# Third layer of a four-layer convolution kernel: the 3x3 filter on two rows at once with four products instead of six

**Profile.** The page is one execution under the profiler, slowest core; times in us unless marked ns, Lnnn a source line. Parts: engine busy times, 40 slices in busy tenths (PEclk is TensorE's granted clock), DMA queues, the critical chain, the costliest instruction groups (busy, mean ns, idle before and its releaser), DMA issues. The chain is left out here.

```text
span 13864.8 us, 314775 instructions
## 1 busy us (share of the span) xinstructions
PE 13296.2 (96%) x130266; PEld 9296.9 (67%) x130266; DVE 6964.2 (50%) x15422; ACT 5451.2 (39%) x11157; POOL 2040.2 (15%) x1508
## 2 busy tenths in 40 slices
PE   7999999999899989999999999999998999999998
PEld 6877444677677765666666666666665877787877
DVE  0001777333345444444444444444445777777777
ACT  0000111211133333444444444444444676666676
POOL 0000222000000540000000000000001444333443
PEclk9999999999999999999999999999999999999999
DMA  4333665946655875444444454444443222222222
GB/s 128 134 131 109 160 161 153 163 93 135 127 154 154 215 192 56 59 56 55 58 59 55 56 58 58 55 56 58 58 55 65 51 52 53 53 52 51 53 51 48
DMA packets 2314183, 1243.88 MB, mean 90 GB/s; under 512 B 1860697, under 2 KB 2226768, under 8 KB 2233444
## 3 DMA queue, kind: packets, MB, share of 16 engines
q1 hardware_dynamic: 2045700, 1121.51, 41.8%
q10 hardware_dynamic: 267232, 104.65, 3.2%
HBM read 642.39 MB, written 450.74 MB: 79 GB/s over the span
## 5 line engine op out<-in xcount | busy, mean ns | idle before, releaser
L1526 PE MATMUL l_c<-l_wa,l_xa 128*128 128x288 f32 x12288 | 3204.9, 411 | 5.6 <-issue 5.1
L1526 PEld LDWEIGHTS l_c<-l_wa,l_xa 128*128 128x128 f32 x12288 | 2254.2, 190 | 900.1 <-issue 212.1
L1607 ACT ACTIVATE l_qkv<-l_c 128x288 f32<-128x288 f32 x2048 | 728.8, 408 | 2362.8 <-PE l_c L1530 2362.8
L1693 DVE TENSOR_TENSOR l_z<-l_f,l_ks 94x384 f32<-94x384 f32 x1024 | 566.5, 553 | 2170.5 <-ACT l_ks L1612 2170.5
L1281 PE MATMUL l1h_ps<-l1h_ring,l1h_w 96*96 96x256 f32 x6120 | 1326.6, 379 | 50.6 <-ACT l1h_ring L1229 46.9
L1052 PE MATMUL l1v_ps<-l1v_rows,l1v_w 96*96 96x256 f32 x6120 | 1326.0, 378 | 32.1 <-ACT l1v_rows L1025 32.1
L1996 PEld LDWEIGHTS l_e<-k_ident,l_turn 128*112 128x112 f32 x9900 | 1084.3, 134 | 258.4 <-issue 130.4
L1281 PEld LDWEIGHTS l1h_ps<-l1h_ring,l1h_w 96*96 96x96 f32 x6120 | 998.7, 163 | 378.4 <-issue 47.3
L1996 PE MATMUL l_e<-k_ident,l_turn 128*112 128x128 f32 x9900 | 1162.6, 276 | 92.5 <-DVE l_out L2158 86.4
L1052 PEld LDWEIGHTS l1v_ps<-l1v_rows,l1v_w 96*96 96x96 f32 x6120 | 990.5, 162 | 367.2 <-issue 31.1
L2079 ACT ACTIVATE l_spread<-l_e 112x512 f32<-112x512 f32 (+1 forms) x1584 | 860.5, 569 | 730.6 <-PE l_e L1996 709.9
(11 more groups left out here) (231 smaller groups left out, 18716.4 us busy)
## 6 DMA issues: line engine op xcount, KB each, us to landing
l0a_x<-x_px_dram SPq DMA_DIRECT2D x128, 1176.0 KB, 5.2
l0b_x<-x_in_dram SPq DMA_DIRECT2D x128, 493.8 KB
l_xa<-x_dram SPq DMA_DIRECT2D x1280, 48.0 KB, 4.0
l_xb<-l_xa SPq DMA_DIRECT2D x768, 72.0 KB
l_x<-x3p_dram SPq DMA_DIRECT2D x132, 384.0 KB
l_out<-x_dram SPq DMA_DIRECT2D x528, 96.0 KB
out_dram<-l_out SPq DMA_DIRECT2D x132, 384.0 KB
x_dram<-l0b_out ACTq DMA_DIRECT2D x256, 193.5 KB, 3.1
```

Of the source, the lines that this page charges most:

```text
L1526: nc.tensor.matmul(bank[h][:, 0:OUTC], xa[:, k, row * PW + h * 128 + dx:row * PW + h * 128 + dx + 128], wa[:, b, dx, :], start=(dx == 0), ...
L1607: nc.scalar.activation(qkv[:, j % 4, m, :], bank[m % 2][:, 0:OUTC], ACT.Copy).then_inc(conv_out, 1)
```

**Starting point.**

| what | value |
|---|---|
| time, median of 3 runs | 13860.85 us (13852.76 to 13888.82) |
| the profiled execution: its time, its span | 13866.59 us, 13864.8 us |
| busy over the whole span | PE 13296.2 us (96%), DVE 6964.2 (50%), ACT 5451.2 (39%), POOL 2040.2 (15%) |
| busy in 7000 to 9000 us, inside the third layer | PE 2000.00 us, DVE 911.24, ACT 833.93, POOL 49.93 |
| granted TensorE clock in 7000 to 9000 us | 1.00 of full speed |
| mean busy share of the 16 DMA engines in 7000 to 9000 us | 0.48 |

**Reference program.**

```python
# --- layer 2 (conv_preact), counted from 0: x = x + _L2_conv_ref(_gn(x), ...)
def _L2_conv_ref(x, w_hidden, b_hidden, w_dw, b_dw, gamma, beta, w_out, b_out):
    B, C, H, W = x.shape                                       # 4, 48, 256, 256
    C6, C2 = (C * 6, C * 2)                                    # 288, 96
    hidden = _conv2d(x, w_hidden, b_hidden)                    # 1x1, 48 -> 288
    qkv = _conv2d(hidden, w_dw, b_dw, groups=C6, padding='SAME')   # 3x3, depthwise
    q, k, v = jnp.split(qkv, 3, axis=1)
    # q, k in patches of 8x8:
    out = jnp.fft.irfft2(jnp.fft.rfft2(q_patch) * jnp.fft.rfft2(k_patch), s=(8, 8))
    mu, var = jnp.mean(out, axis=1), jnp.var(out, axis=1)      # over the 96 channels
    normed = (out - mu) / jnp.sqrt(var + EPS) * gamma + beta
    return _conv2d(v * normed, w_out, b_out)                   # 1x1, 96 -> 48
```

**Modification.** Two neighbouring rows of the output are computed together. From the four input rows d0 to d3 that they need, GpSimd makes four combinations (d0 - d2, d1 + d2, d2 - d1, d1 - d3), two pairs of rows at a time; each combination goes through one product over 128 partitions and one over 20, into a PSUM bank of its own (m0 to m3). One output row is m0 + m1 + m2, the other is m1 - m2 - m3. ScalarE copies m1 and m2 out, VectorE makes m0 + m1 and m3 - m1, and GpSimd adds m2 to both. The second row comes out with its sign turned: in the product of the spectra of q and k that cancels, and for v a negated copy of the output weights turns it back. The normalised patches, the turned pixels and the projection now share banks: `iv` is one bank instead of two, and `tp` takes the place of `tr` and `pr`. The loads keep their number; the copies between partitions are laid out anew.

```diff
 # GpSimd
+            def transform(n, half, i):
+                pool.wait_ge(shifted[n % NR], 48 + 48 * (n // NR))
+                if n >= 2:
+                    pool.wait_ge(conv_done, 16 * (2 * (n - 2) + half + 1))
+                ...
+                nc.gpsimd.tensor_tensor(
+                    pix[:, n % 2, i, half * HALF:(half + 1) * HALF].rearrange("p (r w) -> p r w", w=PW),
+                    in0, in1, op).then_inc(pix_out, 1)
+            def add_second(p, j, g):
+                pool.wait_ge(m2_out, 4 * p + g + 1)
+                pool.wait_ge(m0_out, 4 * p + g + 1)
+                pool.wait_ge(m3_out, 4 * p + g + 1)
+                q = qkv[:, j % 4, 2 * g:2 * g + 2, :]
+                nc.gpsimd.tensor_tensor(q, q, copies[:, g % 2, 1:2, :].broadcast_to([128, 2, OUTC]), ALU.add)\
+                    .then_inc(qkv_out, 1)
+            for p in range(TOTAL + 2):
+                for g in range(4):
+                    if p < TOTAL - 2:
+                        transform(p // 2 + 1, p % 2, g)
+                    if p < TOTAL:
+                        add_second(p, p % PAIRS, g)
+                if p % 2 == 1 and p >= 3:
+                    cut_block((p - 3) // 2)
 # SyncE
+            def copy_left(n, half):
+                sp.wait_ge(pix_out, 8 * n + 4 * (half + 1))
+                ...
+                for i in range(4):
+                    sp.dma_start(left[32 * i:32 * i + 16, n % 2, first:end - 1],
+                                 pix[HI + 32:HI + C, n % 2, i, first + 1:end]).then_inc(left_in[n % 2][half], 16)
+                    sp.dma_start(left[32 * i + 16:32 * i + 20, n % 2, first:end],
+                                 D["k_within"][i, :, ...]).then_inc(left_in[n % 2][half], 16)
+            for n in range(N):
+                if n + 3 < N:
+                    load(n + 3)
+                if n + 2 < N:
+                    shift_columns(n + 2)
+                if n + 1 < N:
+                    copy_left(n + 1, 0)
+                if n >= 1:
+                    store(n - 1)
+                if n + 1 < N:
+                    copy_left(n + 1, 1)
 # TensorE
-            def filters(p, j, b, r):
-                ...
-                for h in range(2):
-                    pe.wait_ge(conv_out, 8 * p + (2 * r + h + 1))
-                    for dx in range(3):
-                        nc.tensor.matmul(bank[h][:, 0:OUTC], xa[:, k, row * PW + h * 128 + dx:row * PW + h * 128 + dx + 128],
-                                         wa[:, b, dx, :], start=(dx == 0), stop=False)
-                for h in range(2):
-                    part = slice(h * HI, h * HI + TAIL)
-                    nc.tensor.matmul(bank[h][:, 0:OUTC], xb[part, k % 2, row, :], wb[part, b, :], start=False, stop=True)\
-                        .then_inc(conv_done, 1)
+            def filters(p, b, g):
+                ...
+                if g == 0:
+                    pe.wait_ge(left_in[k][half], 128 + 128 * (n // 2))
+                bank = (m0, m1, m2, m3)
+                freed = (m0_out, m1_out, m2_out, m3_out)
+                def centre(i):
+                    return nc.tensor.matmul(bank[i][:, 0:OUTC], pix[:, k, i, first:first + 128], wa[:, b, i, :],
+                                            start=(i != 3), stop=(i == 3))
+                def rest(i):
+                    rows = slice(32 * i, 32 * i + 20)
+                    return nc.tensor.matmul(bank[i][:, 0:OUTC], left[rows, k, first:first + 128], wb[rows, b, :],
+                                            start=(i == 3), stop=(i != 3))
+                for i in (1, 2, 0):
+                    if 4 * p + g > 0:
+                        pe.wait_ge(freed[i], 4 * p + g)
+                    centre(i)
+                if 4 * p + g > 0:
+                    pe.wait_ge(freed[3], 4 * p + g)
+                for i in (1, 2, 0):
+                    rest(i).then_inc(conv_done, 1)
+                rest(3)
+                centre(3).then_inc(conv_done, 1)
             def spectrum(q, j, r):
-                pe.wait_ge(conv_out, 2 + 8 * q + 2 * r + 2)
+                pe.wait_ge(qkv_out, 4 * q + r + 1)
 # ScalarE
-            def read_conv(p, j, m):
-                ...
-                nc.scalar.activation(qkv[:, j % 4, m, :], bank[m % 2][:, 0:OUTC], ACT.Copy).then_inc(conv_out, 1)
+            def read_conv(p, g):
+                ...
+                nc.scalar.activation(copies[:, g % 2, 0, :], m1[:, 0:OUTC], ACT.Copy).then_inc(m1_out, 1)
+                ...
+                nc.scalar.activation(copies[:, g % 2, 1, :], m2[:, 0:OUTC], ACT.Copy).then_inc(m2_out, 1)
 # VectorE; add_first(p, j, g) is called four times in a turn
+            def add_first(p, j, g):
+                n = 4 * p + g
+                dve.wait_ge(m1_out, n + 1)
+                dve.wait_ge(conv_done, 4 * n + 3)
+                dve.wait_ge(t_out, 2 * p + 2)
+                nc.vector.tensor_tensor(qkv[:, j % 4, 2 * g, :], m0[:, 0:OUTC], copies[:, g % 2, 0, :], ALU.add)\
+                    .then_inc(m0_out, 1)
+                dve.wait_ge(conv_done, 4 * n + 4)
+                nc.vector.tensor_tensor(qkv[:, j % 4, 2 * g + 1, :], m3[:, 0:OUTC], copies[:, g % 2, 0, :], ALU.subtract)\
+                    .then_inc(m3_out, 1)
```

More of the change, by code:

```diff
@@ L59, in window_rows @@
 def window_rows():
[L61 to L66, removed]
+    a = [(ch, 0, None) for ch in range(C)] + [(ch, 2, None) for ch in range(16)]
+    a += [(ch, 1, None) for ch in range(C)] + [(16 + ch, 2, None) for ch in range(16)]
+    b = []
+    for i in range(4):
+        b += [(32 + ch, 2, i) for ch in range(16)] + [(C, dx, i) for dx in range(3)]
+        b += [(None, None, None)] * (32 - 19)
+    return a + b
 def l3_channels():
@@ L142, in shape_constants @@
         col[s, max(0, 1 - s):W + 1 - s] = 1
-    inside = np.zeros((5, H, PW), np.float32)
-    inside[0, 1:] = col[0]
+    image = np.zeros((3, H + 2, PW), np.float32)
     for s in range(3):
-        inside[1 + s, :H - 1] = col[s]
-    inside[4] = col[0]
-    c["k_inside"] = inside
+        image[s, 1:H + 1] = col[s]
+    first, second, third, fourth = (image[:, k:k + H:2] for k in range(4))
+    within = np.zeros((4, 4, H // 2, PW), np.float32)
+    for i, part in enumerate((first - third, second + third, third - second, second - fourth)):
+        within[i, 0:3] = part
+    within[1, 3] = 1
+    c["k_within"] = within.reshape(4, 4, H // 2 * PW)
+    gk = np.zeros((128, 3), np.float32)
+    for i, g in enumerate(((1, 0, 0), (0.5, 0.5, 0.5), (0.5, -0.5, 0.5), (0, 0, 1))):
+        gk[32 * i:32 * i + 32] = g
+    c["k_gk"] = gk
     f = np.zeros((64, 64), np.float32)
@@ L228, in lay_out @@
     w = i["L2_conv_w_dw"][:, 0]
[L229 to L235, removed]
+    dwa, dwb, bdw = (np.zeros(n, np.float32) for n in ((128, 3, C6), (128, 3, C6), (128, C6)))
+    for p, (ch, dx, _) in enumerate(window_rows()):
+        if ch is not None:
+            (dwa if p < 128 else dwb)[p % 128] = w[:, :, dx].T
+    bdw[32 + 19] = i["L2_conv_b_dw"]
     d["l2_dwa"], d["l2_dwb"], d["l2_bdw"] = dwa, dwb, bdw
@@ L1329, in stage_l2 @@
     OUTC = 6 * C
[L1330 to L1336, removed]
+    N = B * NBLK
+    RP = R // 2
+    ROWS = R + 2
+    RUN = RP * PW
+    HALF = RUN // 2
+    PAIRS = 8
+    TOTAL = N * 2
     PX = 64
     BLKS = 8
+    NR, NX = 3, 3
     with nc.cleanup_on_exit(), ExitStack() as ctx:
@@ L1347, in sem, with before_qkv @@
             return nc.alloc_semaphore(f"l2_{name}")
[L1348 to L1353, removed]
+        raw, pix, left = sb("raw", [128, NR, ROWS * PW]), sb("pix", [128, 2, 4, RUN]), sb("left", [128, 2, RUN])
+        mid = sb("mid", [128, NX, RP * W])
+        wa, wb = sb("wa", [128, B, 4, OUTC]), sb("wb", [128, B, OUTC])
+        qkv = sb("qkv", [128, 4, BLKS, OUTC])
+        early = qkv[:].rearrange("p k n o -> p (k n o)")
+        used = [0]
+        def before_qkv(parts, width):
+            used[0] += width
+            return early[0:parts, used[0] - width:used[0]]
+        win, bdw, gk = before_qkv(C + 1, OUTC), before_qkv(128, OUTC), sb("gk", [128, 3])
+        dwa, dwb, ga, gl = (before_qkv(128, n * OUTC).rearrange("p (t o) -> p t o", o=OUTC) for n in (3, 3, 4, 3))
+        e1, e2 = before_qkv(C + 1, 256), before_qkv(C + 1, 256)
+        tmp, lb = (before_qkv(C + 1, B * 256).rearrange("p (b n) -> p b n", n=256) for _ in range(2))
         a, cinv = sb("a", [128, C2]), sb("cinv", [SLOTS, PX])
-        gb, bout, wout, eps = sb("gb", [128, 2, 4, C2]), sb("bout", [128, 1]), sb("wout", [C2, 64]), sb("eps", [128, 1])
-        qkv = sb("qkv", [128, 4, BLKS, OUTC])
+        gb, bout, wout, eps = sb("gb", [128, 2, 4, C2]), sb("bout", [128, 1]), sb("wout", [C2, 2, 64]), sb("eps", [128, 1])
+        copies = sb("copies", [128, 2, 2, OUTC])
         ks, z = sb("ks", [SLOTS, 2, 2, 2, C2]), sb("z", [SLOTS, 2, 2, 4, C2])
@@ L1361, in stage_l2 @@
         tt = sb("tt", [C2, 2, 2, 512])
-        out = sb("out", [HI + C, 2, R // 2, W])
+        out = sb("out", [HI + C, 2, RP, W])
```

(133 more changed lines are left out.)

122 lines of the change are left out of this document (63 added, 59 removed).

**After the run.** Change in run time: -4.2%.

| | before | after |
|---|---|---|
| time, median of 4 runs each | 13856.81 us (13852.42 to 13888.82) | 13283.41 us (13280.52 to 13286.46) |
| ratio after to before, 95% interval | | 0.9581 [0.9565, 0.9598] |

The change makes the kernel 573 us faster. The forecast was 12990 us, 867 us faster: the direction and the cause hold, the size was 293 us too large.

The account below looks back on a forecast made before the run. TensorE was taken to bound the third layer: turns fall from 20.9 to 17.5 us, 3.4 us less, times 256 is 870 us, with some 10 us of preparation coming back, giving 12990 us, range 12820 to 13400 us.

Parts of the forecast that it names:

- What bounds the third layer: Third layer: TensorE sets the pace, busy for all 2000 us read; a turn takes 20.9 us, 256 turns 5360 us.
- the filter group at 2.8 us: TensorE, each of four groups a turn: 8 wide passes 2.1 us plus narrow passes 0.7 us, instead of 3.70 us.
- the concern that those of 20 rows would not overlap: TensorE's narrow passes cost 0.26 us each, 2.1 us a group; turn 22.9 us, time about 14370 us; slower 0.06.
- the other work: TensorE's work in a turn outside the four filter groups: 6.1 us, which stays.
- the 0.2 us allowed for waits: Third layer, each turn: 0.2 us allowed for waits, making 17.3 us into 17.5 us.
- The other engines: Per turn VectorE rises from 9.5 to 13.1 us, ScalarE stays at 8.7, GpSimd takes 11; all fit into 17.3 us.
- The preparation: More preparation gives back some 10 us of the 870 us gain.

**Why the forecast had the direction right and the size wrong.**

The third layer is made in 256 turns of four image rows, each with four filter groups, 1024 in all. A wide pass is one of the two passes of an f32 product over 128 partitions; a narrow product is over 57 partitions before and 20 after; the spectrum is the next work on the filtered rows, over 64 partitions.

**What bounds the third layer: right.** The forecast took TensorE as the pace of the third layer and read the gain from its passes alone. TensorE was busy for 1999.94 of 2000 us after the change, at full clock. Cutting GpSimd's second addition from 1.41 to 0.39 us, with all its waits in place, left the time where it was (0.9587 against 0.9581 of the time before).

**The main cause of the 573 us.** A filter group has 8 wide passes instead of 12. A wide pass of 288 columns costs 0.243 us, so 4 x 0.243 x 1024 = 995 us go. Making two of the wide products twice, which puts the 4 passes back, raised the time by 992 us. Of this gain about 390 us (2 x 0.19 us a group) were paid back at once in changes between 128-row products and those in bands of 64 or 32 rows: 2 a group before, 4 after. Putting two such changes a group into the kernel before, with the same products in another order, made it 371 us slower (ratio 1.0267 [1.025, 1.0284]). 995 - 390 is the some 600 us by which 256 turns became shorter (20.95 to 18.6 us).

**The step that failed: the filter group at 2.8 us, with the rest of the turn unchanged.** The forecast added 2.1 us for 8 wide passes to 0.7 us for the narrow ones. The narrow ones took 0.70 us, and the concern that those of 20 rows would not overlap did not come true: 8 passes on four bands start in two steps of four. The wide ones took 1.65 + 0.68 = 2.33 us, since the narrow products stand between them and cut the stretch in two. That is 0.7 us a turn in all: the four groups took 11.9 us and not 11.2 (two of 3.03 us, and two of 2.93 that begin without a change). The spectrum, now behind a wide product instead of a narrow one of the same form, went from 0.74 to 0.82 us, 0.3 us a turn; the other work had also been put 0.25 us too low, mostly because every group of the kernel before was taken at 3.70 us where two of four took 3.60: these follow transposes over 128 partitions and begin without a change there too. Against this the 0.2 us allowed for waits did not come. Together 0.7 + 0.3 + 0.25 - 0.2 = 1.05 us a turn, 270 of the 293 us. The trace of before would have warned of it: 3.11 us for a stretch of 12 passes, though the passes inside it start 0.243 us apart, which makes 2.92. The 2.1 us for 8 wide passes were right for one stretch: with the wide products put first they took 2.13 us.

The Trainium skill, "TensorEngine Tiling (Array Packing)", section "Tiling Modes", says that changing the tiling mode, and not just the tile, drains TensorE. The traces agree in that a change costs time, and give the price here: 0.2 us a change. From the narrow products of 57 rows to the spectrum of 64 rows, where both use bands of 64 rows, there was none (0.236 us from pass to pass).

**The other engines: off the path, by a small margin.** The forecast gave VectorE 13.1 us a turn and GpSimd 11; they took 14.6 (1574.49 us in 107.5 turns) and 10.7. VectorE's excess is waiting for GpSimd, inside its own operations: y times the scale took 1182 ns and not 559, the small operation that makes the shift of the normalisation 623 and not 161. It cost nothing in this kernel. It did as soon as TensorE was shortened: with the wide products put first, one change of form less, the kernel took 13162.6 us, 133 us less by the ratios, and with GpSimd's addition shortened as well 13091.0 us, where that change of form showed its full 207 us.

**The preparation: the right term, some 6 us short.** The forecast allowed 10 us. The first filter group started 16.4 us later than before, 1 us of it inherited from the layers ahead; TensorE waited 17.9 us for the copies between partitions that the first group needs. The end of the layer cost 2 us more. So of the 604 us between the first and the last wide pass 586 are left, and by that the two profiled executions differ (13866.59 and 13280.52 us); the medians lie 573 us apart, 13 us less, which is within the spread of the kernel before (13852 to 13889 us).

**What to carry to other kernels.**

Count passes, and count changes of form with them: an algebraic saving that needs small products beside large ones paid about 0.2 us here for each change from 128 rows to bands, and as much for each change back. Put products of one form together, and let what follows a narrow product use the same bands. And before the order is tightened, look at how much the second busiest engine has left: here one change of form less was worth 207 us of TensorE's time, and only some 130 of them could be had.

**What the runs showed of the hardware that was not expected.**

- A change of form is paid for in two passes: the first f32 pass of 288 columns after it started 0.331 to 0.336 us after the last one, and the second wide one 0.347 us after the first, against 0.242 us in a stretch of one form.
- Eight passes over 20 partitions on four bands of 32 rows take 0.70 us, the time of two passes and a change.
- A VectorE operation with two operands in SBUF that starts while GpSimd works on SBUF is held up, in the rows below until GpSimd's instruction ends. In the timeline of the kernel after, by engine:

```profile
8004.27 0.98 DVE L1813 TENSOR_TENSOR l_ya<-l_y,l_gb 128x384 f32<-128x384 f32 x1 [0.72 <-ACT l_y L1692]
```

```profile
8003.74 1.10 POOL L1430 TENSOR_TENSOR l_pix<-l_raw 128x516 f32<-128x516 f32 x1
```

  The transform ends at 8004.84, the product 0.41 us later; alone it takes 0.56 us, so most of it ran after the transform. VectorE's operations that read PSUM were not held up: the product of the spectra, which always met GpSimd at work here, took 549 ns, and 553 ns in the kernel before, where GpSimd was busy for 50 of 2000 us; the statistics of the inverse took 247 and 245 ns. The Trainium skill, "SBUF — State Buffer", section "SBUF: two separate sides", describes the pair of ports that VectorE and GpSimd share as an exclusive lock for the whole instruction; the traces agree for operations with two SBUF inputs (1182 ns on the mean instead of 559 for y times the scale).
- Less work made the kernel slower: with GpSimd's second additions left out, it waited up to 32.7 us for VectorE's output and then ran its transforms in bursts of up to 5.6 us, VectorE fell behind, TensorE stood idle for 2.84 us at a time, and after it the same six wide passes took 3.01 us instead of 1.65. The clock granted for the 8 us behind the idle stretch was 0.50, so 1.2 instead of 2.4 GHz, and 0.91 on the mean of the layer, against 1.00 in the kernel after; the time rose to 14074.7 us.
